# A macaron layer in fp32: router and shared expert as one lead stage, a new split of the shared chunks, and another order of the attention scores

## The chip, the cores and the metric

One Trainium2 chip, one core. The metric is the device time of one execution in microseconds (us).

## The reference

The input x has 16384 tokens (32 sequences of 512) of width D = 256, all in float32. Each layer norm has no affine part. The feed-forward part ffn has a shared expert of inner width I = 512 and E = 32 routed experts of the same width, one for each token.

```
def ffn(x):                                   # x [16384, 256]
    shared = (silu(x @ sg) * (x @ su)) @ sd
    logits = x @ gate_w                       # [.., 32]
    e, score = argmax(logits), sigmoid(max(logits))
    xs = (x * score)[argsort(e)]
    d = (silu(xs @ rg[e]) * (xs @ ru[e])) @ rd[e]
    return shared + d[inverse order]
x = x + 0.5 * ffn(layernorm(x))
x = x + att(layernorm(x))       # att(z) = z + proj(softmax(q k^T / 4, |i - j| <= 128) v), 16 heads of 16
x = x + 0.5 * ffn(layernorm(x))
```

## The kernel before

The work is cut into 32 chunks of 512 tokens (CH = 512, four tiles of 128: J = 4), so NCH = 32 and NTL = 128 tiles. Each product that needs fp32 accuracy is done as three fp32r products of high and low halves (hi x hi, hi x lo, lo x hi): ScalarE (ACT) copies the high half, VectorE (DVE) subtracts to get the low one. The kernel is a row of stages, each with its own tiles and semaphores and with a barrier of all engines at its end (`semaphores`, L66 to L80). The order of each engine's work is written out by hand; each engine executes its own list in order, and so do the DMA queues of SP and POOL.

The function `ffn` (L1923) runs for each of the two feed-forward parts, tags f1 and f2:

- `router` (L86), 32 chunks: SP loads x (L150); DVE normalizes (`norm`, L197 to L205; POOL takes the root, L190; `scale`, L213); SP stores the normalized chunk to xn_d (L154); TensorE (PE) turns it (`turn`, L275), ACT copies (L258), PE forms the logits in fp32 (L284), and DVE finds the one-hot choice (`route`, L221 to L232). In the first part SP also fills the grouped buffer with zeros, for the scatter that comes later: 20 fills of 1 MB (`clear`, L160), 15 in the loop (one for two chunks) and 5 behind it, and one of 4 MB (L177).
- `places` (L292): the place of each token in the order by expert. One long chain on DVE.
- `shared_ffn` (L462) with `scatter`: the shared expert. It loads and splits the three weights (L544, L677, L692), and for each chunk turns the normalized tokens (L752), forms gate and up in four slices of 128 (L779, banks psG and psU, two of each), ACT takes silu (L667), DVE multiplies (`h`, L720), ACT makes h_hi (L671), DVE h_lo (L722). The down product of chunk c - 1 (L764) stands behind slice 0 of chunk c, and DVE adds x (L710); SP stores y (L563). Beside that POOL multiplies normalized rows by their scores (L603) and scatters them by expert with indirect DMAs (L594). In f1 it does all 32 chunks, and POOL a group of 4 tiles for each; in f2 it does 16 chunks, and POOL a group of 8 tiles for each.
- `routed_ffn` (L803): the routed experts on the grouped tokens. Not touched.
- in f2 only, `shared_ffn` with `gather`: the other 16 chunks. POOL gathers the routed rows of two chunks by indirect DMA (L616, 8 in all) and adds them (L626) to x of the chunk itself and to y_d of a chunk that the first 16 made; SP stores both (L563, L566).

`attention` (L1117) lies between the two parts: 32 batches of 512 tokens, 4 quads of 4 heads in each, 4 steps (key tiles t) in each quad. In step t PE does `turned` of the next tile (scores with keys on the partitions, L1816 and L1819, for ACT's exp, L1558 and L1561), `score` of tile t of the quad two ahead (L1801, for DVE's row maxima, L1680), the sum with v (L1831), and some jobs from the list SLOTS (projections and turns through the two psM banks), each of which ACT and DVE empty (`pr_lo`, L1648, is one). A tile has 2 or 4 uses (USES = [2, 4, 4, 2]); in each step uses 0 and 1 come first, then the jobs, then uses 2 and 3. There are three score banks and two banks for `turned`.

```
                            maxima(b_, g_, t, uses[0:2])     # DVE, one step
                            jobs_at(st - 1, "b")
                            jobs_at(st, "a")
                            maxima(b_, g_, t, uses[2:])
```

## Time and profile before

| | us |
|---|---|
| median of three runs | 5191.82 (5186.88 to 5194.12) |
| the profiled execution | 5190.84 |
| its span, first to last instruction | 5189.3 |
| PE busy | 4637.7 (89%) |
| DVE busy | 2908.8 (56%) |
| ACT busy | 1952.5 (38%) |
| POOL busy | 2334.5 (45%) |
| f1: router, places, shared | 194.5, 47.1, 607.9 |
| f1: routed | 744.5 |
| attention | 1865.4 |
| f2: router, places, shared with scatter | 180.8, 47.0, 360.7 |
| f2: routed, shared with gather | 763.6, 377.8 |

The stages add up to the span. Busy time is the time in which an engine had an instruction under way; matmuls are pipelined, so a busy PE is not PE at its peak. PEld is PE's weight load, which overlaps its products. SPq is the queue of DMA issues on SP. In a timeline a row has the start, the length, the engine, the line, and what was written from what; x8 means eight instructions merged; the bracket says how long the engine stood idle before it and what released it. PEclk is TensorE's granted clock as a share of 2.4 GHz.

### The profile page before, as it was taken

Reading aid. Unit: us, or ns where it says so; the run is one execution under the profiler, and the core shown is the slowest. Engines: PE = TensorE matmul, PEld = TensorE weight load, DVE = VectorE, ACT = ScalarE, POOL = GpSimd, SP = SyncE. Lnnn points to the kernel's source line nnn. Section 1 sums busy time; section 2 is a strip of 40 time slices with the busy share of each in tenths; the row PEclk is TensorE's granted clock in tenths of the full one; section 3 lists DMA queues with packets and bytes.
Section 4 is the critical chain, followed back from the end, with each engine's and each line's share of the span. In section 5 each row is a group of like instructions: output and inputs, shape, how many; then the busy total and the mean of one; then the engine's idle time right before and its main releaser. Section 6 shows DMA issues by size and latency. Waiting matters only on the chain. (4 is left out here: it accounts for less than half of the span.)

```text
span 5189.3 us, 103116 instructions
## 1 busy us (share of the span) xinstructions
PE 4637.7 (89%) x28124; PEld 3739.2 (72%) x28125; DVE 2908.8 (56%) x8494; ACT 1952.5 (38%) x4001; POOL 2334.5 (45%) x2285
## 2 busy tenths in 40 slices
PE   8599997999995999998999899989588799999788
PEld 8488886888884666666666666669477688888676
DVE  7755453333335777777777777768655233333444
ACT  1133332333332555555555555532122233333222
POOL 1133333455553554454455445421355355553653
PEclk9799998999997999999999999985799899999899
DMA  8744443333333554554455455436354334332653
GB/s 264 234 132 143 144 146 116 125 122 120 130 108 102 147 144 140 140 146 135 141 142 146 134 143 146 141 112 197 128 172 158 117 113 137 116 125 86 189 160 119
DMA packets 536612, 734.53 MB, mean 142 GB/s; under 512 B 44032, under 2 KB 395264, under 8 KB 536320
## 3 DMA queue, kind: packets, MB, share of 16 engines
q1 hardware_dynamic: 484096, 563.02, 35.5%
q0 software_dynamic: 52224, 167.82, 10.2%
q8 instruction: 159, 2.61, 0.2%
q14 instruction: 133, 1.09, 0.1%
HBM read 438.63 MB, written 289.93 MB: 140 GB/s over the span
## 5 line engine op out<-in xcount | busy, mean ns | idle before, releaser
L1680 DVE CUSTOM_DVE_ANT_0 at_masked<-at_psS,at_beyond 128x384 f32<-128x384 f32 (+1 forms) x2048 | 893.1, 486 | 411.5 <-PE at_psS L1801 405.7
L1561 ACT ACTIVATE at_probT<-at_psT 128x384 f32<-128x384 f32 x1024 | 449.4, 489 | 364.5 <-PE at_psT L1819 363.6
L1801 PE MATMUL at_psS<-at_k_st,at_q_st 96*128 96x384 f32 (+1 forms) x2048 | 564.2, 328 | 16.5 <-DVE at_nmax L1680 12.7
L1801 PEld LDWEIGHTS at_psS<-at_k_st,at_q_st 96*128 96x128 f32 x2048 | 383.0, 195 | 142.7 <-DVE at_nmax L1680 111.0
L1488 POOL TENSOR_SCALAR_AFFINE_SELECT at_probT<-at_probT 128x512 f32<-128x512 f32 x384 | 246.3, 642 | 498.6 <-ACT at_probT L1561 477.0
L1558 ACT ACTIVATE at_probT<-at_psT 128x512 f32<-128x512 f32 x512 | 278.1, 595 | 406.8 <-PE at_psT L1816 406.8
L1819 PE MATMUL at_psT<-at_q_st,at_k_st 98*128 98x384 f32 x1024 | 375.7, 388 | 58.0 <-issue 42.4
L1831 PE MATMUL at_psC<-at_probT,at_v_col 128*32 128x256 f32 (+1 forms) x4096 | 395.7, 451 | 4.0 <-issue 3.4
L1492 POOL TENSOR_SCALAR_AFFINE_SELECT at_probT<-at_probT 128x512 f32<-128x512 f32 x384 | 244.3, 636 | 236.8 <-ACT at_probT L1558 236.4
L1819 PEld LDWEIGHTS at_psT<-at_q_st,at_k_st 98*128 98x128 f32 x1024 | 198.9, 205 | 152.0 <-ACT at_probT L1561 81.1
L1003 DVE TENSOR_TENSOR f2e_h<-f2e_act_g,f2e_psU 128x512 f32<-128x512 f32 x148 | 101.7, 687 | 248.8 <-PE f2e_psU L1051 248.8
L1007 DVE TENSOR_TENSOR f2e_hT_lo<-f2e_psH,f2e_hT_hi 128x512 fp32r<-128x512 f32 x148 | 102.3, 691 | 242.4 <-ACT f2e_hT_hi L956 242.4
L1003 DVE TENSOR_TENSOR f1e_h<-f1e_act_g,f1e_psU 128x512 f32<-128x512 f32 x144 | 98.9, 687 | 243.1 <-PE f1e_psU L1051 243.1
L1007 DVE TENSOR_TENSOR f1e_hT_lo<-f1e_psH,f1e_hT_hi 128x512 fp32r<-128x512 f32 x144 | 99.6, 692 | 237.2 <-ACT f1e_hT_hi L956 237.2
L1816 PE MATMUL at_psT<-at_q_st,at_k_st 98*128 98x512 f32 x512 | 216.7, 425 | 13.3 <-DMA at_q_st<-at_mT_lo 12.8
L921 POOL TENSOR_TENSOR f2e_w_lo<-f2e_raw,f2e_w_hi 128x3072 fp32r<-128x3072 f32 x32 | 218.2, 6818 | 2.8
L921 POOL TENSOR_TENSOR f1e_w_lo<-f1e_raw,f1e_w_hi 128x3072 fp32r<-128x3072 f32 x32 | 218.1, 6816 | 2.8
L919 POOL TENSOR_SCALAR f2e_w_hi<-f2e_raw 128x3072 fp32r<-128x3072 f32 x32 | 88.8, 2775 | 289.6 <-PE f2e_psO L1071 285.6
L919 POOL TENSOR_SCALAR f1e_w_hi<-f1e_raw 128x3072 fp32r<-128x3072 f32 x32 | 88.8, 2774 | 279.0 <-PE f1e_psO L1071 274.8
L1071 PE MATMUL f2e_psO<-f2e_w_hi,f2e_hT_hi 128*128 x592 | 179.6, 303 | 1.7 <-DVE f2e_hT_lo L1007 1.7
L1071 PE MATMUL f1e_psO<-f1e_w_hi,f1e_hT_hi 128*128 x576 | 174.8, 304 | 1.7 <-DVE f1e_hT_lo L1007 1.7
L1680 DVE DVE_READ_ACCUMULATOR2_ANT at_nmax<- 128x1 f32 x2048 | 169.2, 83 | 0.0
(384 smaller groups left out, 14068.1 us busy)
## 6 DMA issues: line engine op xcount, KB each, us to landing
stack_d<-at_pr_hi SPq DMA_DIRECT2D x128, 512.0 KB, 2.8
at_k_st<-stack_d SPq DMA_DIRECT2D x128, 384.0 KB, 4.9
at_q_st<-stack_d SPq DMA_DIRECT2D x256, 192.0 KB, 5.5
stack_d<-at_pr_lo SPq DMA_DIRECT2D x128, 256.0 KB, 3.2
grouped_d<-zeros SPq DMA_DIRECT2D x20, 1024.0 KB, 7.5
f2e_x<-grouped_d SPq DMA_DIRECT2D x148, 128.0 KB, 2.1
routed_d<-f2e_o SPq DMA_DIRECT2D x148, 128.0 KB, 1.7
f1e_x<-grouped_d SPq DMA_DIRECT2D x144, 128.0 KB, 2.1
```

The source lines that it names most:

```text
L921: pool.tensor_tensor(w_lo[:, v * WN:(v + 1) * WN], raw[v][:], hi.bitcast(F32), ALU.subtract).then_inc(split_ok, 1)
L1007: dve.tensor_tensor(hT_lo[u % 2][:], psH[:], hT_hi[u % 2][:].bitcast(F32), ALU.subtract).then_inc(hlo_ok, 1)
L1071: last = pe.matmul(psO[u % 2][:, 0:D], hT[u % 2][:, k * P:(k + 1) * P], w[:, ds(slot * WN + (WD + k * D), D)], start=(g == 0), stop=(g == ...
L1488: pool.affine_select(out=left, in_=left, compare_op=ALU.is_ge, fill=0.0, base=P - WINDOW, pattern=[[0, QUAD], [1, P]], channel_multiplier= ...
L1492: pool.affine_select(out=right, in_=right, compare_op=ALU.is_ge, fill=0.0, base=WINDOW - P, pattern=[[0, QUAD], [-1, P]], channel_multipli ...
L1558: act.activation(probT[t][:, 2 * i:2 * i + 2, 0:2 * P], bank[:].rearrange("p (h q) -> p h q", h=2), ACT.Exp).then_inc(ex_ok, 1)
L1561: act.activation(probT[t][:, i, :], bank[:, 0:3 * P], ACT.Exp).then_inc(ex_ok, 1)
L1680: last = dve.tensor_tensor_reduce(masked[(USE_AT[t] + i) % S_BANKS][:, n * 2 * P:n * 2 * P + w].rearrange("p (a c) -> p a c", c=P), psS[(U ...
L1801: last = pe.matmul(psS[(USE_AT[t] + i) % S_BANKS][:, n * 2 * P:n * 2 * P + w], q_st[g][0:ROWS, head, t * P:(t + 1) * P], k_st[g][0:ROWS, h ...
L1816: pe.matmul(out[:].rearrange("p (h q) -> p h q", h=2), left, q_st[g][0:ROWS_MAX, 2 * i:2 * i + 2, qs], start=True, stop=True).then_inc(t_p ...
L1819: pe.matmul(out[:, 0:w], left, q_st[g][0:ROWS_MAX, i, qs], start=True, stop=True).then_inc(t_ps, 1)
L1831: last = pe.matmul(psC[i * VW:(i + 1) * VW, FIRST[t] * P:FIRST[t] * P + w], v_col[v][:, t, QUAD * g + i, :], probT[t][:, i, 0:w], start=(t ...
```

## The change

The diff also makes a small change in attention. In words:

- `router` becomes `lead_ffn`, which does what the router did for all 32 chunks and the shared expert for the first 8 of them. It runs in 8 groups; group i has the four slices m of shared chunk i, and beside slice m each engine does one step of the router's work for one routed chunk (`turned_at`, `routed_at`, `scaled_at`, `normed_at`). The one turned copy of chunk i + 1 serves both; POOL makes its high half, DVE its low half, both from SBUF. The logits share the two banks psO with the down product. The split weights are made here and kept for the later shared stages.
- The zero fills of the first part: one for each group, the other 12 and the tail behind the last y store.
- `shared_ffn` takes the split weights. With `scatter` it does 24 chunks in f1 and 13 in f2; POOL multiplies and sends in 16 groups of 8 tiles, spread over the chunks, with no copy of the places. With `gather` it does the last 11 chunks; POOL only gathers, and DVE adds the routed rows, once for the chunk itself and 21 times in all for the chunks of the earlier stages, in a ring of three tiles.
- In attention, the scores are read in the order of tiles 0, 3, 1, 2, and a tile with two uses has one in each half of its step.

```diff
-def router(nc, s, tag, x_d, xn_d, gate_w, onehot, top_logit, ident, fill):
+def lead_ffn(nc, s, tag, x_d, xn_d, y_d, per, lead, gate_w, shared_w, sw_hi, sw_lo, onehot, top_logit, ident, fill):
...
+        ORDER = [(-1, 1)] + [(i, k) for i in range(lead) for k in range(per) if (i, k) != (lead - 1, 1)]
...
+        def chunk_of(i, k):
+            return i + 1 if k == 1 else lead + (per - 1) * i + k - (k > 1)
...
+        def routed_at(i, m):
+            at = (i, m - 1) if m else (i - 1, 3)
...
+        def scaled_at(i, m):
+            at = (i, m + 1) if m < 3 else (i + 1, 0)
...
+        def normed_at(i, m):
+            at = (i, m + 2) if m < 2 else (i + 1, m - 2)
...
+                def pass_on(i, k):
+                    u = side(i, k)
+                    sp.wait_ge(xn_ok, seq(i, k) + 1)
+                    sp.dma_start(chunk(xn_v, chunk_of(i, k)), xn[u][:]).then_inc(xn_out[u], 16)
+                    ahead = away(i, k, 2)
+                    if ahead:
+                        load_x(*ahead)
...
+                def body(i, v, w):
+                    for k in range(per):
+                        if exists(i, k):
+                            pass_on(i, k)
+                        if k == 1:
+                            if positive(i):
+                                store(i - 1, 1 - v)
+                                if exists(i, 1):
+                                    load_added(i + 1, 1 - v)
+                            if fill:
+                                clear(i)
...
+                each_group(sp, body)
+                store(lead - 1, 1)
                 if fill:
+                    for i in range(lead, s.PARTS):
+                        clear(i)
...
+                    pool.tensor_scalar(xT_hi[v][:], xT[side(i, 1)][:], 1.0, 0.0, ALU.mult, ALU.add).then_inc(hi_ok, 1)
...
+                        at = turned_at(i, m)
+                        if at:
+                            copy_turned(*at)
...
+                        if m == 0 and positive(i):
+                            for j in range(J):
+                                add(i - 1, j, 1 - v, w if v else w - 1)
+                        if m == 2 and exists(i, 1):
+                            low(i, i + 1, 1 - v)
+                        for at, task in ((scaled_at(i, m), scale), (routed_at(i, m), route), (normed_at(i, m), norm)):
+                            if at:
+                                task(*at)
...
+                        if m == 0 and positive(i):
+                            down(i - 1, 1 - v, former)
+                            former = {0: (y_ok, J * i - 1), 1: (y_ok, J * i)}
+                        at = routed_at(i, m)
+                        if at:
+                            logits(*at, former[lg_bank(*at)])
+                            former[lg_bank(*at)] = routed(*at)
+                        at = turned_at(i, m)
+                        if at:
+                            turn(*at)
...
-def shared_ffn(nc, s, tag, x_d, xn_d, y_d, first, count, gate_w, up_w, down_w, place, ident, scatter=None, gather=None):
+def shared_ffn(nc, s, tag, x_d, xn_d, y_d, first, count, sw_hi, sw_lo, place, ident, scatter=None, gather=None):
...
+        def groups_at(c):
+            def until(n):
+                return min(GROUPS, 2 + n * GROUPS // count)
+            return range(until(c), until(c + 1))
...
+        def others_at(c):
+            def until(n):
+                return min(len(OTHERS), max(0, n - 1) * len(OTHERS) // (count - 1))
+            return range(until(c), until(c + 1))
...
+                for c in range(count):
+                    if c + 2 < count:
+                        sp.wait_ge(t_ok, c + 1)
+                        load_tokens(c + 2)
+                    if gather and 0 < c < count - 1:
+                        sp.wait_ge(own_ok, c)
+                        load_x(c + 1)
+                    if c:
+                        store(c - 1)
+                        if scatter and c + 1 < count:
+                            load_x(c + 1)
+                    if scatter:
+                        for g in groups_at(c):
+                            load_source(g)
                     else:
...
+                        for n in others_at(c):
+                            store_other(n)
+                            if n + RING < len(OTHERS):
+                                load_other(n + RING)
...
+                def scale_rows(g):
+                    u, i = g % 2, g // 2
+                    pool.wait_ge(source_in[u], 16 * i + 16)
+                    if i:
+                        pool.wait_ge(sent[u], 16 * GT * i)
+                    pool.tensor_tensor(scaled[u][:], source[u][:],
+                                       scatter[1][:, g * GT:(g + 1) * GT].unsqueeze(2).broadcast_to([P, GT, D]),
+                                       ALU.mult).then_inc(scaled_ok, 1)
+                def send(g):
+                    pool.wait_ge(scaled_ok, g + 1)
+                    for j in range(GT):
                         pool.indirect_dma_start(
...
+                            out=scatter[0], out_offset=bass.IndirectOffsetOnAxis(ap=place[:, g * GT + j:g * GT + j + 1], axis=0),
+                            in_=scaled[g % 2][:, j, :], in_offset=None).then_inc(sent[g % 2], 16)
+                def fetch(into, c, landed):
+                    for j in range(J):
+                        pool.indirect_dma_start(
+                            out=into[:, j, :], out_offset=None, in_=gather[1],
+                            in_offset=bass.IndirectOffsetOnAxis(ap=place[:, c * J + j:c * J + j + 1], axis=0)
+                        ).then_inc(landed, 16)
...
                 if scatter:
+                    scale_rows(0)
+                    pool.wait_ge(scatter[2], 16 * s.PARTS + 16)
+                    for g in range(GROUPS):
+                        if g + 1 < GROUPS:
+                            scale_rows(g + 1)
+                        send(g)
                     for u in range(2):
...
+                def add_own(c, u, i):
+                    dve.wait_ge(x_in[u], 16 * i + 16)
+                    dve.wait_ge(own_in[u], 16 * J * i + 16 * J)
+                    dve.tensor_tensor(own[u][:], own[u][:], x[u][:], ALU.add).then_inc(own_ok, 1)
+                def add_other(n):
+                    u, i = n % RING, n // RING
+                    dve.wait_ge(other_y_in[u], 16 * i + 16)
+                    dve.wait_ge(other_in[u], 16 * J * i + 16 * J)
+                    dve.tensor_tensor(other[u][:], other[u][:], other_y[u][:], ALU.add).then_inc(other_ok, 1)
...
+                        if m == 1 and gather:
+                            for n in others_at(c):
+                                add_other(n)
+                        if m == KI - 2 and not is_last(c):
                             lo_of(c + 1, 1 - u)
-                split_weight(0)
-                split_weight(1)
+                        if m == KI - 1 and gather:
+                            add_own(c, u, i)
...
+        S_TILE, S_AT = [0, 3, 1, 2], [0, 4, 8, 2]
+        HALVES = {2: ((0,), (1,)), 4: ((0, 1), (2, 3))}
...
-                            uses = range(USES[t_]) if within(b_) else range(0)
-                            exps(b_, g_, t_, uses[0:2])
+                            uses = HALVES[USES[t_]] if within(b_) else ((), ())
+                            exps(b_, g_, t_, uses[0])
                             for one in jobs_of(b, J * g + t - 1, "b") + jobs_of(b, J * g + t, "a"):
                                 job(*one)
-                            exps(b_, g_, t_, uses[2:])
+                            exps(b_, g_, t_, uses[1])
...
-                            uses = range(USES[t]) if within(b_) else range(0)
-                            maxima(b_, g_, t, uses[0:2])
+                            uses = HALVES[USES[S_TILE[t]]] if within(b_) else ((), ())
+                            maxima(b_, g_, S_TILE[t], uses[0])
                             jobs_at(st - 1, "b")
                             jobs_at(st, "a")
-                            maxima(b_, g_, t, uses[2:])
+                            maxima(b_, g_, S_TILE[t], uses[1])
...
-                            turns = range(USES[t_]) if within(b_) else range(0)
+                            turns = HALVES[USES[t_]] if within(b_) else ((), ())
                             bs, gs = later(b, g, 2)
-                            reads = range(USES[t]) if within(bs) else range(0)
-                            def some(pair):
-                                for i in pair:
-                                    if i in turns:
-                                        turned(b_, g_, t_, i)
-                                    if i in reads:
-                                        score(bs, gs, t, i)
+                            reads = HALVES[USES[S_TILE[t]]] if within(bs) else ((), ())
+                            def some(half):
+                                for one, other in itertools.zip_longest(turns[half], reads[half]):
+                                    if one is not None:
+                                        turned(b_, g_, t_, one)
+                                    if other is not None:
+                                        score(bs, gs, S_TILE[t], other)
...
-                            some((0, 1))
+                            some(0)
...
-                            some((2, 3))
+                            some(1)
...
+        lead = s.NCH // 4
+        late = 0 if out_d is None else LATE
+        count = s.NCH - lead - late
...
-            router(nc, s, tag + "r", x_d, xn_d, w["gate_w"], onehot, top_logit, ident,
-                   (grouped_d, routed_d[s.NTL * P:, :], zeros, filled) if first else None)
+            lead_ffn(nc, s, tag + "r", x_d, xn_d, y_d, s.NCH // lead, lead, w["gate_w"], shared_w, sw_hi, sw_lo, onehot, top_logit,
+                     ident, (grouped_d, routed_d[s.NTL * P:, :], zeros, filled) if first else None)
             places(nc, s, tag + "p", onehot, top_logit, score, place, tile_run, run_expert, run_end, more_quads, ones_bf, upper_bf, ident)
-        shared_w = (w["shared_gate_w"], w["shared_up_w"], w["shared_down_w"])
-        count = s.NCH if out_d is None else s.NCH // 2
-        shared_ffn(nc, s, tag + "s", x_d, xn_d, y_d, 0, count, *shared_w, place, ident, scatter=(grouped_d, score, filled))
+        shared_ffn(nc, s, tag + "s", x_d, xn_d, y_d, lead, count, sw_hi, sw_lo, place, ident, scatter=(grouped_d, score, filled))
         routed_ffn(nc, s, tag + "e", grouped_d, routed_d, w["routed_gate_w"], w["routed_up_w"], w["routed_down_w"],
                    tile_run, run_expert, run_end, more_quads, ident)
-        if out_d is not None:
-            shared_ffn(nc, s, tag + "t", x_d, xn_d, out_d, count, s.NCH - count, *shared_w, place, ident,
+        if late:
+            shared_ffn(nc, s, tag + "t", x_d, xn_d, out_d, lead + count, late, sw_hi, sw_lo, place, ident,
                        gather=(y_d, routed_d))
```

## Rows read from the trace of the kernel before

**Rows 1.** Windows by stage: length, busy (count) by engine, PEclk, DMA share, GB/s.

```profile
0.00:194.50 194.50, 166.65 (x768) 162.70 (x769) 150.58 (x609) 35.65 (x65) 33.65 (x43) 1.00 0.85 274
241.60:849.50 607.90, 579.13 (x3328) 495.07 (x3328) 296.49 (x451) 187.86 (x324) 195.05 (x192) 0.98 0.44 141
1594.00:3459.40 1865.40, 1655.99 (x11136) 1129.08 (x11136) 1363.47 (x5356) 936.00 (x2049) 918.96 (x1359) 0.96 0.49 138
3459.40:3640.20 180.80, 164.09 (x768) 161.69 (x768) 149.28 (x608) 34.37 (x64) 32.44 (x34) 0.50 0.60 186
3687.20:4047.90 360.70, 302.04 (x1664) 259.48 (x1664) 175.80 (x227) 96.04 (x164) 188.44 (x160) 0.94 0.51 168
4811.50:5189.30 377.80, 309.42 (x1664) 263.46 (x1664) 184.80 (x227) 94.91 (x163) 207.64 (x176) 0.91 0.51 160
```

**Rows 2.** Timeline, one chunk of the first router, DVE and PE weight loads.

```profile
92.93 1.57 PEld L275 LDWEIGHTS f1r_psT<-ident,f1r_xn 128*128 128x128 f32 x8 [0.28 <-DVE f1r_xn L213]
93.29 1.41 DVE L197 BATCH_NORM_STATS2 f1r_stats<-f1r_x 128x6 f32<-128x256 f32 x4 [0.41 <-DMA f1r_x<-in_x]
94.48 3.54 PEld L284 LDWEIGHTS f1r_psL<-f1r_gw,f1r_xnT 128*128 128x128 f32 x16
98.68 1.40 DVE L197 BATCH_NORM_STATS2 f1r_stats<-f1r_x 128x6 f32<-128x256 f32 x4 [0.33 <-DMA f1r_x<-in_x]
```

**Rows 3.** Timeline, one chunk of the shared stage with scatter, second part.

```profile
3803.09 0.50 PE L779 MATMUL f2s_psG<-f2s_xT_hi,f2s_w_hi 128*128 128x512 f32 x1 [0.23 <-DVE f2s_xT_lo L697]
3804.32 0.69 DVE L722 TENSOR_TENSOR f2s_h_lo<-f2s_h,f2s_h_hi 128x512 fp32r<-128x512 f32 x1 [0.69 <-ACT f2s_h_hi L671]
3805.95 0.28 PE L764 MATMUL f2s_psO<-f2s_w_hi,f2s_h_hi 128*128 128x256 f32 x1
3808.58 0.28 PE L764 MATMUL f2s_psO<-f2s_w_hi,f2s_h_lo 128*128 128x256 f32 x1
```

**Rows 4.** Timeline, start and end of the first shared stage.

```profile
255.88 0.80 PE L779 MATMUL f1s_psG<-f1s_xT_hi,f1s_w_hi 128*128 128x512 f32 x1 [3.62 <-DVE f1s_w_lo L692]
261.17 0.63 PE L779 MATMUL f1s_psG<-f1s_xT_hi,f1s_w_hi 128*128 128x512 f32 x1
845.51 0.39 SPq L563 DMA_DIRECT2D y_d<-f1s_y  x1
```

**Rows 5.** Timeline of SP's queue at the end of the first router.

```profile
180.63 9.74 SPq L160 DMA_DIRECT2D grouped_d<-zeros  x5
187.41 2.97 SPq L160 DMA_DIRECT2D grouped_d<-zeros  x1
```

**Rows 6.** Timeline, POOL's multiply beside h_lo, first and second part.

```profile
419.32 2.14 DVE L722 TENSOR_TENSOR f1s_h_lo<-f1s_h,f1s_h_hi 128x512 fp32r<-128x512 f32 x1 [0.69 <-ACT f1s_h_hi L671]
3806.97 3.60 POOL L603 TENSOR_TENSOR f2s_moved<-f2s_source,f_score 128x2048 f32<-128x2048 f32 x1
3807.69 3.43 DVE L722 TENSOR_TENSOR f2s_h_lo<-f2s_h,f2s_h_hi 128x512 fp32r<-128x512 f32 x1 [0.69 <-ACT f2s_h_hi L671]
3811.51 0.19 PEld L764 LDWEIGHTS f2s_psO<-f2s_w_hi,f2s_h_hi 128*128 128x128 f32 x1 [2.85 <-DVE f2s_y L710]
3814.14 0.33 PEld L764 LDWEIGHTS f2s_psO<-f2s_w_lo,f2s_h_hi 128*128 128x128 f32 x1
```

**Rows 7.** Last stage: POOL's gathers and adds (ns min/median/max), a 128x1024 subtraction.

```profile
L616 POOL DMA_INDIRECT f2t_moved<-routed_d,f2t_place_c x128: 942/949/1964, 4812.8 to 5119.3; - x128
L626 POOL TENSOR_TENSOR f2t_total<-f2t_source,f2t_moved x16: 4558/4582/4642, 4835.3 to 5150.1; 128x2048 f32<-128x2048 f32 x16
4821.68 1.22 DVE L692 TENSOR_TENSOR f2t_w_lo<-f2t_wu_raw,f2t_w_hi 128x1024 fp32r<-128x1024 f32 x1
```

**Rows 8.** Attention: timeline at a quad's first step; sum of five windows.

```profile
2413.15 0.75 DVE L1648 SCALAR_TENSOR_TENSOR at_pr_lo<-at_psM,at_bqk,at_pr_hi 128x512 fp32r<-128x512 f32 x1
2413.95 0.86 PEld L1776 LDWEIGHTS at_psM<-ident,at_ctxt 128*128 128x128 f32 x8 [1.12 <-DVE at_pr_lo L1648]
sum 1500.00, PE 1360.84 PEld 929.07 DVE 1114.67 ACT 770.98 POOL 759.67; mean PE 272.17 PEld 185.81 DVE 222.93 ACT 154.20 POOL 151.93
```

648 lines of the change are left out of this document (380 added, 268 removed).

## The prediction

> **What bounds it now.** I read the page's busy line and slices first, then cut the span at the stage borders, then read one period of each stage that the change touches. The table by stage [rows 1] says that TensorE (PE) is the busy engine nearly everywhere, but not equally: the routers and the two shared stages of the second feed-forward part are the loose ones. The first shared stage does 32 chunks in 607.9 us (18.2 us each, less start and end), the two of the second part do 16 each in 360.7 and 377.8 us, so nearly 21 and 22 us a chunk for the same arithmetic. In the router [rows 2] PE loads fp32 weights of 128x128 for the logits (3.54 us a chunk) and turns 8 blocks (1.57 us), VectorE (DVE) runs 5.06 us of work a chunk back to back, and the period is 5.39 us: both are full, and none of this work is shared with the long fp32r products. Its clock column says 1.00 in the first router and 0.50 in the second [rows 1], yet PE takes the same time for the same work (166.7 and 164.1 us), so I take both to run at the lower level, 1.2 GHz. In a shared chunk [rows 3] 12 gate and up products take 2.86 us (3803.09 to 3805.95), 24 down products 2.75, so PE needs 4 x 2.86 + 2 x 2.75 and about 0.9 for the turn = 17.8 us, and DVE only about 9: PE bounds.
>
> **The change, part by part.** My sums run against the profiled execution, 5190.84 us (span 5189.3), which lies 1.0 below the median of 5191.82.
>
> Lead stage, one group of one shared and four routed chunks. PE: 11.4 + 5.5 = 16.9 us of products, plus four logits and four turns. At the lower level those are 4 x (3.54 + 1.57) = 20.4, total 37.3. At the upper level nothing in the trace shows the logits; 12 products at the lower level take 5.29 us [rows 4], 1.85 times the 2.86, so I take 20.4 / 1.85 = 11.0, total 27.9. DVE: per slice h (0.69), a wait for ScalarE (0.69) and h_lo (0.69) [rows 3], 2.0 us with the overlap, plus norm, route and scale of one routed chunk, 5.06 [rows 2]: 7.1 us. Slice 2 adds the low part from SBUF (1.2 us, as the 128x1024 subtraction [rows 7]). In slice 0 the four adds wait for the down products, which end 5.5 us after the slice, so it takes 11.0. With about 0.4 of waiting at slice starts: 11.3 + 7.1 + 8.3 + 7.1 = 33.8, so DVE becomes the bound. Down's second block needs a bank that DVE frees in route, and its third one an add behind scale, route and norm: a PE stall of up to 4 us a group. After a stall of 2.85 us PE still loads in 0.33 instead of 0.19 us 2.6 us later [rows 6], which costs 1 to 2 us more. I take 35 us a group; ends 33 and 38.5 (37.3 plus stalls).
>
> First part. Lead: about 22.5 us to the first product (x load, norm, turn, three weight splits of 1.22 us), 8 x 35, then 7.2 to the last y store (845.5 less 255.9 + 32 x 18.2 [rows 4]) and 2.5 for the last logits: 312. Then SP's zero fills. Before, 15 of 20 went out inside the loop and five followed behind the last store, 9.74 us in all and 3.0 each once the queue was full [rows 5]. Now 8 go out inside and 12 behind the last y store, which itself waits for the last add: 9.7 + 7 x 3.0 + 3.0 for the tail + 1.0 = 35 us, in which all engines wait at the stage's end. Lead ends at 347 against 194.5: +152.5. The places stage is untouched. Shared stage: 24 chunks of 18.15, start 10.5 instead of 14.3 (255.9 less 241.6; the weights are split already), end 11.2 = 457. SP's and POOL's queues: x, y and source loads stay in the same order but for the source, asked for right behind x. POOL's multiply is now 16 of 3.60 us instead of 32 of 1.89. While it runs, an h_lo that starts is held: 2.14 us in the short one, 3.43 in the long [rows 6], normal 0.69 [rows 3]. A long one cost the second part (360.7 - 27 for start and end) / 16 - 18.1 = 2.7 us a chunk; one that falls elsewhere in the chunk costs nothing. Bounds 0.2 and 2.9, I take 1.3 here: 21. So 478 against 607.9: -130. First part +22.
>
> Attention. The scores of quad g+2 are read in the order of tiles 0, 3, 1, 2, and two-use tiles are split over both halves of a step. Before, DVE did both uses of tile 0 (four maxima) and only then pr_lo, for which PE stood 1.12 us [rows 8]. With one use in the first half, pr_lo comes 0.69 us earlier, once in each of 128 quads: 88 us; DVE's and PE's loads of the four steps are nearer to each other as well. PE was idle in 139 of 1500 us [rows 8], 173 over the stage [rows 1], the most there is to gain; below nothing: a new wait for a score bank. I take 0.47 us a quad, 60, since the next wait stands close behind; ends 0 and 110.
>
> Second part. Lead: 19.9 to the first product, 280, end 14 = 314 against 180.8: +133; no fills. Shared with scatter: 13 chunks: 10.5 + 236 + 11.3 + 16 multiplies, now closer together, at 1.7 = 285 against 360.7: -76 (ends 264 and 304). POOL needs 16 x (8 x 1.25 + 0.9 + 3.6) = 232 us, just hidden. Last stage: 11 chunks instead of 16. POOL's 4.58 us add [rows 7], which blocked h_lo for as long, goes. DVE gets one add of its own and 2.1 of others a chunk, 1.2 us each: 9 + 3.7 of 18.2 us, spread over slices 1 and 3, nearly hidden: 18.7 a chunk (ends 18.2 and 21). DMA moves 56 MB in it, 180 us at the 312 GB/s that a share of 0.51 for 160 GB/s [rows 1] implies: hidden, but near. 10.5 + 206 + 11.3 = 228 against 377.8: -150. POOL's gathers, 128 x 1.25 us (0.95 and 0.3 between two) = 160 us, are hidden too: beside a DVE with two-input subtractions they have a median of 0.949 us and only once 1.96 [rows 7]. The Trainium skill (SBUF — State Buffer, "SBUF: two separate sides") warns that a VectorE instruction which holds the shared port pair keeps GpSimd from writing descriptors; for DVE's adds that would be rival (e), and the median speaks against it. Second part -93.
>
> Sum: 22 - 60 - 93 = -131, so 5060 us.
>
> **Rivals.**
> (a) The lead stage stays bound by PE at the lower level for logits and turns: 38.5 a group, 16 x 3.5 = +56, 5116. For it: both routers ran so; against: the long products keep PE dense. 14%.
> (b) The order of the scores moves nothing, the waits only change names: +60, 5120. For it: DVE is busy 73% and each wait has another behind it; against: 1.12 us recur in each quad. 17%.
> (c) The long multiplies fall on h_lo of the last slice or of slice 0 each time, 2.7 us in both parts: 16 x 1.4 + 16 x 1.0 = +38, 5098. 9%.
> (d) The fills drain faster than SP's 3.0 us, or attention gains all of its 110: -50, 5010. 11%.
> (e) DVE's two-input instructions in the last stage hold up the gathers: 32 x 1.2 + 44 x 0.69 = 69 us on top of 160, and POOL binds with 229 where PE needs 205: +24, 5084. For it: the one gather of 1.96 us. 4%.
> (f) Fusing overlaps nothing, DVE's in-order waits string the parts together: 4 x 5.39 + 18.2 = 39.8 a group, +77, 5137. 5%.
> (g) Slower than before: the stall in each group drops PE's clock to 1.2 GHz, and the work never lifts it again. Then four slices of 5.29, down 10.2, logits and turns 20.4 make 51.8 a group: 16 x 16.8 = +269, 5329. It decides from 35 + 131 / 16 = 43.2 us a group on. For it: the stall of up to 4 us is longer than the one in [rows 6]; against: that stage, with such a stall in each chunk, kept a mean clock of 0.94 [rows 1]. 3%. The Trainium skill (TensorE: Matmul & The Clock Gate, "HAM oscillation — how this bites in real kernels") tells of such a kernel, bursts between waits that begin cold each time.
>
> **Numbers.** The forecast's own case has 37%. Its ends: 33 to 36.5 us a group, multiplies 0.5 to 2.3, attention 30 to 90, which is about 5005 to 5115. The range 4990 to 5140 takes in (a) to (f) alone and leaves out pairs of them and (g), about 2 in 10. A measurement can tell 0.2%, 10 us, from no change. Slower by more: (g) and a sum of (a), (b) and (c) with dearer terms, 4%; within 10 us 1%; faster 95%.
>
> **What would show it.** The first lead stage should end near 347 us with SP's fills alone on the chain for some 35 us; a group should take 35 us with DVE busier than PE; its logits should load in about 0.18 us instead of 0.33. Attention should be 1805 us and the 1.12 wait on pr_lo mostly gone. The shared stages should be 478, 285 and 228 us, with h_lo of 3 to 4 us beside the multiplies in the first two and none in the last. The prediction is wrong if the fills cost far from 35 us, if a group is outside 33 to 38.5, or if attention keeps its 1865.

## The result, and the profile after

Four runs of the kernel after have a median of 5044.48 us (5041.98 to 5045.69), beside 5190.4 for the kernel before on the same chip: a ratio of 0.9718, with a 95% interval of 0.9701 to 0.9735. The profiled execution took 5041.98 us, with a span of 5040.4. The change makes the kernel faster by about 146 us where the forecast had 131.

The first view is the table by stage, the counterpart of [rows 1]: the two lead stages (first and fourth row), the first shared stage, attention, the second shared stage, the last stage. The columns are busy time of PE, PEld, DVE, ACT and POOL, then granted clock, DMA share and GB/s.

```profile
0.00:334.00 334.00, 245.01 (x1536) 219.89 (x1537) 219.76 (x716) 76.06 (x133) 42.02 (x51) 0.90 0.59 189
382.00:855.80 473.80, 439.63 (x2496) 378.90 (x2496) 225.01 (x336) 138.35 (x241) 187.34 (x144) 0.98 0.48 151
1599.20:3393.30 1794.10, 1642.05 (x11136) 1120.83 (x11136) 1365.92 (x5356) 961.35 (x2049) 918.41 (x1358) 0.97 0.50 143
3393.30:3697.00 303.70, 249.62 (x1536) 223.97 (x1536) 219.51 (x715) 74.86 (x132) 40.84 (x42) 0.89 0.47 144
3744.00:4040.90 296.90, 241.54 (x1352) 207.63 (x1352) 127.81 (x185) 75.62 (x131) 185.99 (x144) 0.92 0.56 182
4802.40:5040.40 238.00, 205.34 (x1144) 177.68 (x1144) 127.46 (x186) 62.84 (x110) 137.87 (x128) 0.94 0.74 237
```

Against the stages of before:

| stage | before | forecast | after | forecast change | change |
|---|---|---|---|---|---|
| f1 router / lead | 194.5 | 347 | 334.0 | +152.5 | +139.5 |
| f1 shared with scatter | 607.9 | 478 | 473.8 | -130 | -134 |
| attention | 1865.4 | 1805 | 1794.1 | -60 | -71 |
| f2 router / lead | 180.8 | 314 | 303.7 | +133 | +123 |
| f2 shared with scatter | 360.7 | 285 | 296.9 | -76 | -64 |
| f2 last stage | 377.8 | 228 | 238.0 | -150 | -140 |
| places and routed experts | | | | 0 | -2 |

The changes add up to the -149 between the two spans. No term is off by more than 13 us. Each stage time here is that of one traced execution. In the traces of the other runs that leave a stage as it is, the first shared stage took 5 us less to 1 more than in this table, attention 7 less to 4 more, the second shared stage 12 less to 1 more, and the last stage 4 less to 1 more. A difference smaller than that is not told apart by one trace. But a size that comes out right proves no mechanism, and three of these did not work as the forecast said. Each shows in a few rows.

**A lead group.** The timeline of one group of the first lead stage, only the rows that count (the start, the length, the engine, the line; the bracket is the idle time before and its releaser):

```profile
229.07 0.28 PE L494 MATMUL f1r_psO<-f_sw_hi,f1r_h_lo 128*128 128x256 f32 x1
230.76 0.69 DVE L430 TENSOR_TENSOR f1r_h<-f1r_act_g,f1r_psU 128x512 f32<-128x512 f32 x1
232.74 0.75 DVE L421 SCALAR_TENSOR_TENSOR f1r_y<-f1r_psO,f1r_xa 128x256 f32<-128x256 f32 x2
233.21 0.39 PE L494 MATMUL f1r_psO<-f_sw_hi,f1r_h_hi 128*128 128x256 f32 x1 [3.86 <-DVE f1r_y L421]
...
233.90 0.42 PE L494 MATMUL f1r_psO<-f_sw_lo,f1r_h_hi 128*128 128x256 f32 x1
234.12 0.33 PEld L494 LDWEIGHTS f1r_psO<-f_sw_hi,f1r_h_hi 128*128 128x128 f32 x1
```

PE has done the first two down blocks at 229.3 and stands for 3.86 us, since both banks wait for y adds that DVE has behind scale, route, norm, h and h_lo. About half a microsecond after it starts again its products come every 0.21 us instead of 0.12 and its loads take 0.33 instead of 0.19: the lower level, 1.2 GHz, for 17 products, until 237.1. In the other five groups between the first and the last one the stall is 3.65 to 3.74 us and 13 to 22 products come at the lower level behind it. By ACT's silu of slice 0 (from that of one group to that of the next), six groups in the middle take 34.8 to 36.0 us, 35.3 on average; the first one, which has no down product in it, takes 25.1. The logits are at the upper level now: 16 loads in 1.87 to 1.98 us in most chunks instead of 3.54 [rows 2], 0.19 each instead of 0.33.

**The end of the first lead stage** on SP's queue:

```profile
299.91 0.38 SPq L253 DMA_DIRECT2D y_d<-f1r_y  x1
300.33 30.97 SPq L258 DMA_DIRECT2D grouped_d<-zeros  x12
331.34 2.90 SPq L288 DMA_DIRECT2D routed_d<-zeros  x1
```

**The multiply beside h_lo** in the first shared stage, as in [rows 6]. An h_lo that starts beside a long multiply takes 3.90 instead of 0.69 us, and where it is the last slice's, PE waits with the down product:

```profile
481.10 3.60 POOL L878 TENSOR_TENSOR f1s_scaled<-f1s_source,f_score 128x2048 f32<-128x2048 f32 x1 [22.31 <-DMA f1s_source<-xn_d]
481.35 3.90 DVE L992 TENSOR_TENSOR f1s_h_lo<-f1s_h,f1s_h_hi 128x512 fp32r<-128x512 f32 x1 [0.69 <-ACT f1s_h_hi L943]
485.30 0.39 PE L1034 MATMUL f1s_psO<-f_sw_hi,f1s_h_hi 128*128 128x256 f32 x1 [2.15 <-DVE f1s_h_lo L992]
```

**The end of the second shared stage.** SP stores the last y at 4011.99, but POOL still has one multiply and 16 scatters, and the next stage's first load goes out at 4040.86. For 27 us only POOL and its scatters work:

```profile
4011.99 0.38 SPq L835 DMA_DIRECT2D y_d<-f2s_y  x1
...
4013.28 3.60 POOL L878 TENSOR_TENSOR f2s_scaled<-f2s_source,f_score 128x2048 f32<-128x2048 f32 x1 [1.58 <-DMA grouped_d<-f2s_scaled,place]
...
4036.05 0.96 POOL L885 DMA_INDIRECT grouped_d<-f2s_scaled,place  x1 [0.30 <-issue]
...
4040.86 3.49 SPq L1141 DMA_DIRECT2D f2e_x<-grouped_d  x5
```

**The last stage.** A full chunk takes 19.55 to 20.6 us, not 18.7. Two adds of other chunks' rows stand in slice 1 in front of h of slice 2, hence also in front of the low half of the next chunk's turned rows, and PE waits for that. The second row is a gather of POOL that starts beside the second add; it takes 1.97 us where the usual one takes 0.95:

```profile
4879.98 2.35 DVE L968 TENSOR_TENSOR f2t_other<-f2t_other,f2t_other_y 128x1024 f32<-128x1024 f32 x2
4881.18 1.97 POOL L891 DMA_INDIRECT f2t_other<-routed_d,place  x1 [0.30 <-issue]
4882.25 0.68 DVE L990 TENSOR_TENSOR f2t_h<-f2t_act_g,f2t_psU 128x512 f32<-128x512 f32 x1
4884.59 1.29 DVE L955 TENSOR_TENSOR f2t_xT_lo<-f2t_psT,f2t_xT_hi 128x512 fp32r<-128x512 f32 x2 [0.28 <-ACT f2t_xT_hi L931]
4886.02 0.49 PE L1049 MATMUL f2t_psG<-f2t_xT_hi,f_sw_hi 128*128 128x512 f32 x1 [1.78 <-DVE f2t_xT_lo L955]
```

### The profile page after: what moved, and what is told of

It is laid out like the page before. It is cut to its first block and busy times, and to the rows that moved or that the text cites. A ratio compares the mean times of both kernels' runs of the same rounds, so it can differ in the third digit from the quotient of the medians.

```text
span 5040.4 us, 100176 instructions
## 1 busy us (share of the span) xinstructions
PE 4479.6 (89%) x27996; PEld 3593.7 (71%) x27997; DVE 2873.8 (57%) x8507; ACT 1956.7 (39%) x3968; POOL 2270.9 (45%) x2189
## 5 line engine op out<-in xcount | busy, mean ns | idle before, releaser
L1949 DVE CUSTOM_DVE_ANT_0 at_masked<-at_psS,at_beyond 128x256 f32<-128x256 f32 (+1 forms) x2048 | 909.9, 485 | 328.9 <-PE at_psS L2070 305.4
L2070 PE MATMUL at_psS<-at_k_st,at_q_st 96*128 96x256 f32 (+1 forms) x2048 | 485.9, 320 | 7.3 <-DMA at_q_st<-stack_d 4.4
L1827 ACT ACTIVATE at_probT<-at_psT 128x512 f32<-128x512 f32 x512 | 305.9, 598 | 459.9 <-PE at_psT L2085 459.9
L2088 PE MATMUL at_psT<-at_q_st,at_k_st 98*128 98x384 f32 x1024 | 392.4, 384 | 30.5 <-ACT at_probT L1830 29.6
L2088 PEld LDWEIGHTS at_psT<-at_q_st,at_k_st 98*128 98x128 f32 x1024 | 204.4, 200 | 108.1 <-ACT at_probT L1830 97.9
L2085 PE MATMUL at_psT<-at_q_st,at_k_st 98*128 98x512 f32 x512 | 245.7, 481 | 21.2 <-DMA at_q_st<-at_mT_lo 20.2
L2085 PEld LDWEIGHTS at_psT<-at_q_st,at_k_st 98*128 98x128 f32 x512 | 96.9, 190 | 193.8 <-ACT at_probT L1827 153.8
```

The costliest lines, as they stand in the source:

```text
L1827: act.activation(probT[t][:, 2 * i:2 * i + 2, 0:2 * P], bank[:].rearrange("p (h q) -> p h q", h=2), ACT.Exp).then_inc(ex_ok, 1)
L1949: last = dve.tensor_tensor_reduce(masked[(S_AT[t] + i) % S_BANKS][:, n * 2 * P:n * 2 * P + w].rearrange("p (a c) -> p a c", c=P), psS[(S_A ...
L2070: last = pe.matmul(psS[(S_AT[t] + i) % S_BANKS][:, n * 2 * P:n * 2 * P + w], q_st[g][0:ROWS, head, t * P:(t + 1) * P], k_st[g][0:ROWS, hea ...
L2085: pe.matmul(out[:].rearrange("p (h q) -> p h q", h=2), left, q_st[g][0:ROWS_MAX, 2 * i:2 * i + 2, qs], start=True, stop=True).then_inc(t_p ...
L2088: pe.matmul(out[:, 0:w], left, q_st[g][0:ROWS_MAX, i, qs], start=True, stop=True).then_inc(t_ps, 1)
```

## Experiments: attention

**Attention as before, all else as after.**

```diff
-        S_TILE, S_AT = [0, 3, 1, 2], [0, 4, 8, 2]
-        HALVES = {2: ((0,), (1,)), 4: ((0, 1), (2, 3))}
+        S_TILE, S_AT = [0, 1, 2, 3], [0, 2, 6, 10]
+        HALVES = {2: ((0, 1), ()), 4: ((0, 1), (2, 3))}
```

> The kernel after with attention as it was before (tiles 0 to 3 in order, both uses of a two-use tile in the first half of its step). Theory (the order takes DVE's work on tile 0 from in front of pr_lo in each quad): attention takes some 72 us longer, as it did before (1865 instead of about 1793), the total 5114 to 5120, and PE's wait on nmax is again near 110 us. Rival (b) (the order moves nothing and the two profiles differ in attention for another cause): within 10 us of 5044.

Measured: 5066.33 us median (5054.15 to 5080.22), ratio 0.9776 (0.9751 to 0.9802). Attention takes 1818 us in its trace, neither 1865 nor 1794. So the attention edit is worth 24 us by the traces, 22 by the medians, and the same attention code runs 47 us faster behind the new stages than behind the old ones. Neither theory had room for that.

**Only the order of the tiles as before**, the two uses still split over the halves.

> The kernel after with tiles 0 to 3 in order again, but each of the two-use tiles 0 and 3 still split over both halves of its step. The change had two parts; this tells them apart. If the split is what counts (pr_lo no longer behind both uses of tile 0), attention keeps most of the 72 us: total 5044 to 5065. If the order counts (a two-use tile beside a four-use one in each step), it loses most: 5095 to 5120.

Measured: 5054.57 us median (5050.47 to 5067.53), ratio 0.9742 (0.9720 to 0.9764); attention 1817 us. The total lies where the expectation had it if the split is what counts, but the expectation divided 72 us, and only 24 were there. The view of waits, over 1200 us in the middle of attention, in the run with all of it as before, in this run, and in the kernel after (the sum in us, the times, the longest):

```profile
PEld at_psS L2070 <- DVE at_nmax L1949: 72.5, 132, 1.0
PEld at_psT L2088 <- ACT at_probT L1830: 71.2, 127, 1.8
```

```profile
PEld at_psT L2088 <- ACT at_probT L1830: 77.3, 121, 3.1
PEld at_psT L2085 <- ACT at_probT L1827: 73.8, 118, 0.6
...
PEld at_psS L2070 <- DVE at_nmax L1949: 40.3, 81, 0.8
```

```profile
PEld at_psT L2085 <- ACT at_probT L1827: 106.3, 170, 0.6
PEld at_psC L2100 <- issue: 73.9, 316, 0.4
PEld at_psT L2088 <- ACT at_probT L1830: 73.2, 124, 2.4
```

The split takes 32 us of waiting on the score banks away and puts some 70 on ACT's exp (with two smaller rows of that kind, which are not shown): the waits change their names and the stage gains 1 us. The new tile order on top of it brings the other 23. That is by single traces. By the medians the split is worth 12 us and the order 10, with intervals that overlap. So the 24 us of both together are shown, and how they divide is not settled.

**Where the 47 us went.** In the kernel before, the same view of the same 1200 us has a wait that the run with its attention code lacks. PE stands still ten times, for up to 5.3 us, and nothing that the profile shows releases it. Under it is that stretch's row of a DMA queue that carries instructions:

```profile
PEld at_psT L1819 <- issue: 42.0, 10, 5.3
```

```profile
q8 instruction: 94, 1.54, 0.5%
```

Over the stage there are 12 such stalls. The attention loop has 13 rounds of two batches, 114 us each, so it jumps back 12 times, and there is one stall for each jump. 94 packets with 1.54 MB are 16 KB each, nine for a round. In the run with attention as before this queue moves nothing in the stretch. The stalls hang on how PE gets its instructions. The Trainium skill (Runtime: NRT & Kernel Launch, "Instruction fetch mechanics") says that PE holds 2048 instructions, refilled in blocks of 16 KB, and that a branch out of what is held waits for a fetch; the packet size here agrees with its block. One round of the loop is about 1626 PE instructions (696 products and 696 weight loads, a sixteenth of the 11136 of each in the stage, and 234 others, counted in the built program), so by where it begins it touches seven or eight such blocks. That eight are one too many is my reading; no run counts them. To test that, the next three runs move the loop and change nothing else, with waits that are already met, put on PE where it idles 38 us (200, 512 and 380 of them; two make one instruction):

```diff
+                if tag == "f1p":
+                    for _ in range(200):
+                        pe.wait_ge(cnt_ok, NG)
                 pe.wait_ge(flags_ok, 1)
```

> The kernel before, with 200 waits that are already met (100 instructions in the built program) put on PE in the places stage of the first part, where PE is idle for 38 us. Nothing else moves. In the kernel before PE stands still for 4.2 us at one place of the attention loop in each of 12 rounds, released by nothing that the profile names, and a queue of instructions moves 94 packets of 16 KB in 1200 us of that stage; with the same attention code behind the new lead stage (the run with attention as before) both are gone, and attention takes 1818 instead of 1865 us. Theory (the stalls hang on where PE's loop lies in its stream of instructions): the 12 stalls and those packets vanish, attention takes 1815 to 1820, total 5138 to 5148. Rival (they hang on something else that the lead stage changed, such as data, buffers or the other engines' code): attention stays at 1865, total within 8 us of 5190.

> The same with 512 waits (256 instructions, 16 KB at 64 bytes each). Theory (the position counts modulo a block of 16 KB, the size of the packets): the loop lies as in the kernel before, the 12 stalls stay, attention 1860 to 1870 us, total 5185 to 5200. Rival (any shift of the loop frees it): as in the run with 200 waits.

> The kernel after, with 380 such waits (190 instructions) on PE in the places stage of the first part. Theory (position): the count of PE's instructions in front of the loop puts it where it lay in the kernel before, so a stall of some 4 us a round comes up in attention, with instruction packets of 16 KB; attention takes 1830 to 1845 instead of 1794, total 5080 to 5096. Rival (the new order of the scores is immune, or position does not matter): within 8 us of 5044.

| run | shift of the loop | stalls of PE, issue | 16 KB packets in 1200 us | attention | median | ratio (interval) |
|---|---|---|---|---|---|---|
| before | 0 | 42.0 us, 10 | 94 | 1865 | 5190.4 | |
| before, 200 waits | 100 instructions | none | none | 1844 | 5172.27 | 0.9975 (0.9956 to 0.9995) |
| before, 512 waits | 256 instructions | 41.7 us, 10 | 94 | 1868 | 5188.86 | 0.9997 (0.9978 to 1.0016) |
| after | 0 | none | none | 1794 | 5044.48 | 0.9718 (0.9701 to 0.9735) |
| after, 380 waits | 190 instructions | 53.2 us, 13 | 95 | 1838 | 5080.71 | 0.9789 (0.9761 to 0.9816) |

The rows of the last run, the wait and the queue:

```profile
PEld at_psT L2091 <- issue: 53.2, 13, 5.4
```

```profile
q8 instruction: 95, 1.56, 0.7%
```

All three come out as the theory of position has them: with a shift of 100 instructions the kernel before has no stalls and no packets, with 256 it has them again, and 190 put them into the kernel after, for 44 us in attention. So the position of the loop decides, and the five positions agree with a period of 16 KB; the new stages happened to move the loop off a bad place. Luck, then, and not design. The size missed once: in the shifted kernel before attention fell to 1844, not 1818, and the total to 5172.27, not to 5138 to 5148. There PE waits once a round for DVE instead, which itself stood still with nothing named:

```profile
2220.36 0.43 DVE L1683 CUSTOM_DVE_ANT_0 at_masked<-at_psS,at_beyond 128x256 f32<-128x256 f32 x1 [2.24 <-issue]
2222.07 1.11 PE L1762 MATMUL at_psM<-ident,at_xn 128*128 128x128 f32 x4 [3.01 <-DVE at_mT_lo L1632]
```

In the run with attention as before that stop of DVE is 1.5 to 2.0 us (2.0 to 3.0 here), and PE waits for this tile 0.9 us at most. DVE's own jump is thus the likely home of the other 26 us, but its position was not varied on its own, so this stays open: of the 47 us, 21 are shown to hang on the position of PE's loop.

## Experiments: the lead stage

**Two y adds ahead of h in slice 0.**

```diff
                     for m in range(KI):
+                        if m == 0 and positive(i):
+                            for j in range(2):
+                                add(i - 1, j, 1 - v, w if v else w - 1)
                         dve.wait_ge(act_ok, KI * i + m + 1)
...
                         if m == 0 and positive(i):
-                            for j in range(J):
+                            for j in range(2, J):
```

> The kernel after with the first two y adds of a group ahead of h of slice 0 on DVE, in both lead stages. Theory A (the group is bound by a chain through PE: down waits 3.86 us for these adds, then runs at the lower level for 4 us): stall 1.8 us or less, the products behind it stay at the upper level, a group 31 to 32 us, total 4980 to 5000. Theory B (DVE's own list is the bound, 33.8 us a group as forecast): groups of 34 us or more, total within 16 us of 5044.

Measured: 5000.2 us median (4992.94 to 5003.04), ratio 0.9642 (0.9620 to 0.9663). That is the upper end of theory A. Of the six groups in the middle of the first lead stage five take 31.4 to 31.5 us, and the sixth 33.1. The stall, first in one of the five and then in the sixth:

```profile
116.64 0.38 PE L497 MATMUL f1r_psO<-f_sw_hi,f1r_h_hi 128*128 128x256 f32 x1 [1.68 <-DVE f1r_y L421]
```

```profile
211.24 0.39 PE L497 MATMUL f1r_psO<-f_sw_hi,f1r_h_hi 128*128 128x256 f32 x1 [1.89 <-DVE f1r_y L421]
```

and four groups (first row, 126 us) beside four of the kernel after (second row, 141 us), in the view by windows:

```profile
48.70:174.49 125.79, 112.88 (x769) 101.14 (x769) 107.39 (x357) 35.49 (x66) 20.25 (x20) 1.00 0.62 201
```

```profile
49.28:189.89 140.61, 119.77 (x769) 108.02 (x769) 107.82 (x357) 35.48 (x65) 20.25 (x20) 0.94 0.56 180
```

DVE does the same work, 26.8 and 27.0 us a group, so it was not the bound. The stall is half as long, the granted clock goes from 0.94 to 1.00, and PE is busy 7 us less in four groups. Of the 3.7 us that such a group gains, 2.0 are the stall, and 6.9 / 4 = 1.7 are products that no longer run at the lower level after it. The sixth group shows the second part by itself: its stall is only 0.1 to 0.2 us longer, but 17 products behind it come at the lower level again, and it is 1.6 us longer than the others. In the second lead stage the same happens in two of six groups, behind stalls of 1.77 and 1.86 us.

**All zero fills inside the groups.**

```diff
-                            if fill:
-                                clear(i)
+                        if fill:
+                            if k in (1, 3):
+                                clear(2 * i + k // 2)
+                            if k == 2 and v == 0:
+                                clear(2 * lead + w)
...
-                store(lead - 1, 1)
                 if fill:
-                    for i in range(lead, s.PARTS):
-                        clear(i)
...
+                store(lead - 1, 1)
```

> The kernel after with all 20 zero fills inside the eight groups of the first lead stage (two or three for each) and the tail ahead of the last y store. Theory (the 12 fills and the tail behind the last y store are 34 us in which no engine works, and the queues have room inside): the first lead stage ends near 305 instead of 335, total 5010 to 5018. Rival (inside, the fills stand before the loads of x that the next chunks need, 1 MB at 3 us each): groups of 38 us or more instead of 35.3, and less than 12 us gained.

Measured: 5006.6 us median (5002.42 to 5012.44), ratio 0.9650 (0.9628 to 0.9671). The next stages start 28.6 us earlier, so the lead stage ends at 305, and its groups stay at 34.8 to 36.1. The queues had the room.

## Experiments: the shared stages

**Multiplies of four tiles** (`GT = 4` for `GT = 8`).

> The kernel after with POOL's groups of 4 tiles instead of 8, so 32 multiplies of 1.9 us instead of 16 of 3.6 in each shared stage with scatter. Theory (a multiply costs PE 1.3 us where it is long and about 0.1 where it is short, since h_lo is held for the multiply's length): chunks of the first shared stage near 18.2 instead of 19.05 on average, that stage 18 to 20 us shorter; the second one hardly changes (POOL's own time, now with 32 waits, sets its end, 290 to 310); total 5020 to 5035. Rival (the cost is per multiply, not by its length): first shared stage longer by up to 15 us, total 5045 to 5065.

Measured: 5057.16 us median (5052.08 to 5060.79), ratio 0.9728 (0.9712 to 0.9744). The first shared stage is 21 us shorter than in the kernel after, and 16 to 22 shorter than in the other runs that leave it alone: its chunks take 18.18 us on average where the kernel after has 19.13 (some of them 22.0), and the longest h_lo is 2.1 instead of 3.9 us. So the length of the multiply counts and not their number, and 16 long ones cost 22 x (19.13 - 18.18) = 21 us more than 32 short ones, 1.3 each. But the second stage became 32 us longer, well over the 290 to 310 expected: POOL, its bound, has 32 of its waits and multiplies instead of 16. The total alone would have spoken for the rival.

**The rows to scatter asked for earlier** in the second part.

```diff
-                return min(GROUPS, 2 + n * GROUPS // count)
+                return min(GROUPS, 2 + n * GROUPS // (count - 3 if count < 16 else count))
```

> The kernel after, in the second part's shared stage the loads of the rows to scatter are spread over 10 chunks instead of 13. Theory (POOL sends one group of 8 tiles for each chunk of 19.5 us because SP asks for its rows at that pace, and has 15.5 us of work a group; so it ends 25 to 29 us behind the last y store): the stage ends with the last y store, near 272 instead of 296 us, total 5018 to 5026. Rival (POOL's pace is its own, or the earlier sends hold up PE's chunks by as much): within 6 us of 5044.

Measured: 5037.99 us median (5022.82 to 5042.85), ratio 0.9689 (0.9665 to 0.9712): not told apart from the kernel after by the totals. POOL's pace is told apart: in the middle of the stage it takes 16 to 17 us for the most part from one multiply to the next, instead of 19.4 to 19.6, and its last scatter comes 19 us earlier, 8 us ahead of the last y store. The stage is 10 us shorter, not 25, and even these 10 lie within what the traces with this stage unchanged differ by (12 us). A part of what is missing is on SP's queue: with two such loads in a chunk, SP stands at the second one until POOL has multiplied, and the load of the next chunk's rows behind it comes too late. PE waits 7.5 us for it:

```profile
3949.05 17.06 SPq L822 DMA_DIRECT2D f2s_source<-xn_d  x2
3966.16 0.58 SPq L814 DMA_DIRECT2D f2s_xn<-xn_d  x1
```

```profile
PE f2s_psT L1022 <- DMA f2s_xn<-xn_d: 7.5, 1, 7.5
```

**Ten chunks in the last stage instead of eleven** (`LATE = 10`).

> The kernel after with 14 shared chunks under the second scatter and 10 in the last stage. Theory (PE is idle for 29 us at the end of the stage with scatter, so a chunk moved there costs little): the last stage 19.8 us shorter, the one with scatter 0 to 10 us longer, total 5024 to 5034. Rival (the scatter stretches with the chunks, since SP asks for its rows chunk by chunk): that stage 19 us longer, total within 6 us of 5044.

Measured: 5030.17 us median (5022.51 to 5043.35), ratio 0.9681 (0.9658 to 0.9704). The stage with scatter grew by 9 us (not sure to better than its 12 us of scatter) and the last one shrank by 18; the median fell by 14. So most of the moved chunk's time was free, since PE idled at that stage's end.

**The adds of other chunks in slice 0** (`if m == 0 and gather` for `if m == 1 and gather`).

> The kernel after, in the last stage DVE adds the rows of other chunks behind the y adds of slice 0 instead of behind h_lo of slice 1. Theory (two such adds, 2.35 us, stand before h of slice 2 and so before the low half of the next chunk's turned rows, for which PE waits 1.8 us; in slice 0 DVE is idle for 2.4 us anyway): chunks of 18.4 instead of 19.55 to 20.6 us, the stage 12 us shorter, total 5028 to 5036. Rival (the last stage is held by the gathers or by DMA, whose landings take 7 us): within 4 us of 5044.

Measured: 5028.12 us median (5027.33 to 5048.67), ratio 0.9688 (0.9667 to 0.9709). Every chunk takes 17.9 to 18.2 us, and the last stage is 13 us shorter. So the place of DVE's adds was the whole excess; DMA moved 252 GB/s in it where the kernel after had 237, so that did not bind.

**All together**, with four-tile multiplies in the first shared stage only.

> The kernel after with the four edits that gained: all zero fills inside the groups, two y adds ahead of h in both lead stages, the adds of other chunks in slice 0 of the last stage with 10 chunks there, and multiplies of four tiles in the first shared stage alone. If they add up (34 + 49 + 12 + 14 + 20 us as the stages show them): 4915, range 4905 to 4935. Rival (the shorter groups of the lead stage leave SP's queue no room for the fills, or the last stage with 10 chunks is held by DMA): 4945 to 4970.

Measured: 4937.85 us median (4934.04 to 4950.12), ratio 0.9520 (0.9496 to 0.9544), the fastest of all, 107 us under the kernel after. It lies just above the range of the sum. The lead stages, the fills and the first shared stage gave all they had shown alone; the last stage gave 7 us where the two edits on it had shown 31. Its chunks alternate between 18.3 and 25.5 us, and DVE waits for gathered rows:

```profile
DVE f2t_other L972 <- DMA f2t_other<-routed_d,place: 29.3, 6, 8.4
PEld f2t_psG L1053 <- DVE f2t_h L994: 23.5, 4, 6.9
```

With ten chunks there are 22 other adds in nine of them, and one slice earlier their gathers have not landed when DVE comes to them: the wait is shown, this reason for it is my reading. Each of the two edits gains alone. (The kernel with eleven chunks and the adds in slice 0 beside the rest was not run.)

## Why the prediction was right, and where it was not

- **Lead groups: size right, cause wrong.** 35.3 us against 35. The step "33.8, so DVE becomes the bound" failed: with the same DVE work and two adds moved the group takes 31.4. The sign that went with it, DVE busier than PE, is not there either: in the four groups above PE is busy 119.8 us and DVE 107.8. The bound is a chain: PE's down product waits for y adds that stand behind a routed chunk's steps, and then runs slowly. Both of its parts were in the forecast as an extra (a stall up to 4 us, measured 3.65 to 3.86; 1 to 2 us behind it, measured 1.7). That the sum still gave 35 was luck: a list of DVE's that was too long stood in for a chain. The logits did go to the upper level, so rival (a) is out; 35.3 us a group put (f) with its 39.8 and (g) with its 51.8 out as well.
- **Lead stages 13 and 10 us too long in the forecast.** The term mis-sized is "8 x 35": group 0 has no down product and takes 25.1 us. The fills were right: 30.97 + 2.90 and the gap before them, 34.3 against 35, and moving them gave back 29. So the half of rival (d) that let them drain faster is out.
- **First shared stage: right** (473.8 against 478), and the price of the long multiply too, 1.3 us (1.0 to 1.4 with the scatter of that stage), which the run with four tiles shows. Rival (c), 2.7 us each, is out for this stage.
- **Second shared stage, 12 us longer**, which is as much as its traces differ by. The step that failed is "POOL needs 232 us, just hidden", and every trace with this stage unchanged shows that. The 232 left out that SP asks for POOL's rows once a chunk, so POOL runs at up to 19.6 us a group in the middle of the stage and 17.4 on average, not 14.5, and ends 25 us behind the last y store. PE's part took some 270 us, under the 285.
- **Last stage, 10 us longer.** "Spread over slices 1 and 3, nearly hidden" was wrong: 1.4 to 2.5 us a chunk of DVE's adds reach PE by way of the next chunk's low half. Gathers and DMA did not bind, as forecast, so (e) is out as a bound. But what it describes does happen, and the forecast was wrong to let the median speak against it: the median is 0.946 us, as in [rows 7], yet nine of the 128 gathers take 1.96 or 1.97 us, and these nine are all that start while one of DVE's adds of other rows is under way; each ends 0.8 us behind the add. It costs POOL 1 us in each of nine chunks. The single long gather of [rows 7] stands beside two such DVE instructions too.
- **Attention: 71 against 60, for other reasons.** The step "pr_lo comes 0.69 us earlier, once in each of 128 quads" failed in its count: the waits of the kernel before have that row 30 times, once a batch, 33.7 us in all, where I had seen one and multiplied. It went to 24.9, so it is not "mostly gone". The whole attention edit is worth 24 us, 0.19 a quad and not 0.47; by the traces nearly all of it is the order of the tiles, and for the split alone rival (b), "the waits only change names", was right. The other 47 us are no effect of the attention edit. 21 of them are the position of PE's loop, as the shifted kernel before shows (stalls put into the kernel after cost 44), for the other 26 the cause stays open, and nothing in the sum had either. That 24 and 47 add up to 71, near the forecast 60, is luck. The bound was misread as well: [rows 1] leaves PE idle for 1865.4 - 1656.0 = 209 us over the stage, and the 173 of the forecast are the idle time of five windows scaled up. The row was there to be read, 4 us at L1819 with "issue" as releaser; I took all idle time of PE for waits on DVE.

With the stalls in both kernels (5190.4 and 5080.71) the change gains 110 us, without them in either (5172.27 and 5044.48) 128, each to some 10 us. The forecast of 131 was thus at or a little above what the edit does, and below what was measured.

## What to carry to other kernels

Where a product waits for a bank, look at what stands ahead of the freeing instruction on its engine, and move that one, before counting the engine as the bound; a stall of 4 us of PE here cost half as much again behind it. Work that is hidden under another engine needs its pace checked as well as its sum: which queue hands out its input, and how often. And a stage that an edit does not touch may still move by 2% when code ahead of it grows: compare its waits named "issue" and the instruction packets before crediting an edit.

## What the runs showed of the hardware

- PE stalled 3.6 to 5.5 us at the jump of a loop of some 1626 instructions, or not at all, by its position (stalls at shifts of 0 and 256 instructions and none at 100 in one kernel, none at 0 and stalls at 190 in the other); with the stalls, nine packets of 16 KB were fetched in a round, without them none on that queue.
- After stalls of 3.65 to 3.86 us PE took up at the upper level for 0.5 to 0.8 us, then ran 13 to 22 products at the lower one. After stalls in the same place of 1.65 to 1.78 us none did, in nine groups of twelve; after 1.77, 1.86 and 1.89 us the clock fell in the other three.
- A DVE subtraction that reads two tiles and starts beside a two-input POOL multiply of 3.60 us takes up to 3.9 us instead of 0.69, and 2.1 beside one half as long.
- A gather of POOL that starts beside the second of two DVE adds of two SBUF tiles takes 1.97 us instead of 0.95; all nine such gathers of the last stage do.
